# An 8-core Trainium2 kernel (selective scan, attention, quantised FFN): B broadcast by an fp32 matmul, C by DMA, silu from ScalarE's table, and matmuls of zeros between TensorE's own

## The chip, the cores and the metric

The kernel runs on all 8 cores of one Trainium2 chip. Two cores share one image of four; each does the whole image (the second one turned by 180 degrees) and writes half of it. The metric is the device time of the slowest core in microseconds (us), the median of several executions.

## The reference, cut to what matters

Input is `x` (4, 96, 64, 64). First comes a Mamba-like layer on 8x8 windows of the image, then a sparse 25x25 convolution on four channels, then two layers of linear attention and an FFN with values rounded to fp8. The change touches only the first layer:

```python
x_act = jax.nn.silu(x_norm)                      # per image and channel
h = h + _ss2d(_ln(h, ln1_g, ln1_b), ...)         # h: 8x8 windows, 96 channels

xz = xh @ in_proj_w                              # 96 -> 2*192
xc, z = jnp.split(xz, 2, axis=-1)
xc = conv 3x3, one filter per channel
xc = jax.nn.silu(xc + conv_b)
xs = 4 directions of xc (rows, columns, both reversed)
x_dbl = jnp.einsum('bkdl,kcd->bkcl', xs, x_proj_w)   # -> 6 ranks, 16 B rows, 16 C rows
delta = jax.nn.softplus(dts @ dt_w + dt_b)
h = h * exp(delta * A) + (delta * u) * B         # 192 channels x 16 states, 64 tokens
y = sum over the states of h * C
y = _ln(y, outnorm_g, outnorm_b) * jax.nn.silu(z)
return y @ out_proj_w
```

## The kernel before

**Tiles and loops.** `space_block` cuts the image into 8 chunks of T = 512 tokens (eight windows of 64). A chunk goes through 32 steps `(k, n)`: direction k of 4, and a pair n of states (n on partitions 0 to 63, n + 8 on 64 to 127). The 192 channels are three tiles of 64 channels. In a step, VectorE (DVE) multiplies `drive` = `dd` (delta * u) times B, which stands in a PSUM bank, `b_bank` (L748, two instructions, the second one counted by the semaphore `driven`), and runs the scan `hs` (L761, two instructions). GpSimd (POOL) multiplies `hs` by C (L852), TensorE (PE) adds the result to `y_a` and `y_b` (`add`, L425, three steps behind, `LAG`), and ScalarE (ACT) makes `decay` = exp(A * delta) for the step after (`decays`, L579, a ring of 2).

**B and C.** One row of `rows` must stand on 64 partitions. PE does this by a matmul with a selection matrix `sel_b`: `choose_b` (L411) into `b_bank`, and L394 into `c_bank`, from where ACT copies it to `c_all` (`copy_c`, L586, a ring of 3). `rows` holds the fp32 values as three bf16 parts, made by ACT, DVE and POOL (L625, L780, L628, L890) and put in place by DMA (`copy_rows`). PE gives out its next L394 only after ACT has copied the bank (`c_copied`).

**Work beside the steps.** The work for the chunks before and after is put into steps by `STEPS_OF`: `("prep", CONV_A)` in steps 1, 2, 3 of PE means three of the nine conv taps each. `prep` is the layer norm (MEAN, VAR), conv, projections (RANK, PROJ) and gates; `dt` makes delta in six units; `post` is the norm and the projection at the end of a chunk. `run` has each engine do its part of a step (`main`) and then what stands beside it. All this work has one PSUM bank, `work`, so each use waits for the last reader of the one ahead (`take_bank`). Ahead of the steps `START` does the first chunk's preparation, with nothing beside it.

**Silu.** ACT's loaded table has exp and ln. So `silu` copies the bank to `pre`, forms 1 / (1 + exp(-x)) in `sig` by Exp, Ln, Exp (L600 to L605), and POOL multiplies the two into `xs` or `gate` (L877, L884, L868).

**Queues.** Each engine works in its written order. All DMAs are issued by the SP queue, in order: after `copy_unit(c, v)` the delta unit v stands in `dd` for its direction.

Of the kernel before, what the change touches and what calls it, by code (L numbers as in the profile page):

```python
# [1 line left out]

# [4 lines left out]
F32 = mybir.dt.float32  # L7
BF16 = mybir.dt.bfloat16
# [11 lines left out]
PS = 8  # L20
# [22 lines left out]
CRING = 3  # L43
# [40 lines left out]
        ("prep", RANK): (18,), ("prep", PROJ): (19,), ("dt", 0): (20,), ("dt", 1): (22,),  # L84
# [5 lines left out]
        ("prep", RANK): (18,), ("prep", PROJ): (19, 20), ("dt", 0): (21,), ("dt", 1): (23,),  # L90
# [3 lines left out]
        ("dt", 0): (None,), ("dt", 1): (None,), ("post", 0): (6,), ("post", 1): (10,), ("prep", PROJ): (19,),  # L94
# [3 lines left out]
        ("dt", 2): (1, 1, 2, 3), ("prep", CONV_A): (5, 5), ("dt", 3): (6, 6, 7, 8), ("dt", 4): (9, 9, 10, 11),  # L98
        ("post", 1): (12, 13), ("prep", CONV_B): (15, 15), ("dt", 5): (16, 16, 17, 18),
        ("prep", PROJ): (21,), ("dt", 0): (22, 22, 23, 24), ("dt", 1): (24, 24, 25, 26), ("prep", GATE_A): (27,),  # L100
        ("prep", GATE_B): (28,), ("prep", VAR): (30,),
# [3 lines left out]
                        key=lambda place: place[0]) for engine, places in STEPS_OF.items()}  # L105

# [4 lines left out]
def chunk_of(c, what, n):  # L111

    if what == "post":
        return c - 1
    if what == "dt":
        return c + 1 if n < 2 else c
    return c + 2 if n in (MEAN, VAR) else c + 1


def space_block(nc, d, image, chunks):  # L120

    with ExitStack() as ctx:
# [30 lines left out]
        pre = sb("pre", [128, 2, T])  # L153
        sig = sb("sig", [128, 2, T])
# [4 lines left out]
        parts = sb("parts", [128, 3, T], BF16)  # L159
        rows = sb("rows", [96, K, T], BF16)  # L160
# [8 lines left out]
        yln = sb("yln", [128, T])  # L169
# [3 lines left out]
        rest = yln  # L173
        ysq = pre
# [24 lines left out]
        c_bank = ps("c_bank", [128, T])  # L199
# [20 lines left out]
        rows_copied = [sem(f"rows_copied{k}") for k in range(K)]  # L220
# [4 lines left out]
        act_silu = lambda i: (7, 11, 18, 22)[i]  # L225
        ACT_RANK, ACT_HIGH, ACT_MID = 12, 13, 14
        PA = 22

        DVE_CENT, DVE_REST = 1, 2
        PD = DVE_REST  # L230

        POOL_PAD, POOL_LOW, POOL_GATES = 1, 6, 8
        pool_conv = lambda t: 1 + 2 * (t + 1)
        PP = POOL_GATES
# [7 lines left out]
        COPIES, ROWS = 4 * 16, 3 * 16  # L242
# [19 lines left out]
        def run(name, main, work_part):  # L262

            beside = PARTS[name]
            for what, c, n in START:
                for part in range(len(STEPS_OF[name].get((what, n), ()))):
                    work_part(what, c, n, part)
# [14 lines left out]
        def _(sp):  # L282
# [8 lines left out]
            for dst, src in ((w_proj_a[:, :, :, :], d["w_proj"][0:DA]), (w_proj_b[0:DB, :, :, :], d["w_proj"][DA:DN]),  # L291
                             (w_proj_b[DB:128, :, :, :], d["w_proj"][DA:DN]), (one_row[:, :], d["one_row"]),
                             (w_dt[:, :, :], d["w_dt"]), (a_neg[:, :, :, :], d["a_logs"]), (sel_b[:, :, :], d["sel_b"]),
# [26 lines left out]
            def copy_rows(c, directions):  # L320

                sp.wait_ge(prep_pool, at(c, PP, POOL_LOW))
                sp.sem_inc(unit_seen, 1)
                for k in directions:
                    if c:
                        sp.wait_ge(c_ready, at(c - 1, NS, NPAIRS * (k + 1)))
                    for part in range(3):
                        sp.dma_start(rows[32 * part:32 * part + 32, k, :],
                                     parts[32 * k:32 * k + 32, part, :]).then_inc(rows_copied[k], 16)
# [20 lines left out]
            load_prep(1)  # L350
            sp.wait_ge(field_cleared, 16)
            copy_rows(0, (0,))
            copy_unit(0, 0)
            copy_unit(0, 1)
            copy_rows(0, (1, 2, 3))
            load_prep(2)
            for c in range(chunks):
                for v in range(2, NV):
                    copy_unit(c, v)
                if c + 1 < chunks:  # L360
                    copy_rows(c + 1, (0, 1))
                    copy_unit(c + 1, 0)
                    copy_rows(c + 1, (2,))
                    copy_unit(c + 1, 1)
                if c + 3 < chunks:
                    load_prep(c + 3)
                if c:
                    store(c - 1)
                    load_post(c)
                if c + 1 < chunks:  # L370
                    copy_rows(c + 1, (3,))
# [4 lines left out]
        def _(pe):  # L376
            pe.wait_ge(const_first, 16 * NFIRST)
# [5 lines left out]
            def main(c, s):  # L383
# [4 lines left out]
                k, n = STEPS[s]  # L388
# [3 lines left out]
                if s or c:  # L392
                    pe.wait_ge(c_copied, at(c, NS, s))
# [11 lines left out]
            def choose_b(c, s):  # L405
# [3 lines left out]
                if n == 0:  # L409
                    pe.wait_ge(rows_copied[k], at(c, ROWS, ROWS))  # L410
# [1123 lines left out]
```

## Time and profile before

| | |
|---|---|
| median of 3 executions | 1626.65 us (1626.09 to 1628.1) |
| profiled execution | 1625.25 us, of which span of the slowest core (7) 1623.5 us |
| spans of the eight cores | 1615.9 to 1623.5 us |
| start, ahead of the first `drive` of core 7 | 0 to 81.3 us |
| the 256 steps | 81.3 to 1430.8 us |
| last chunk's `post` | to 1461.7 us |
| convolution, attention and FFN | to 1623.5 us |
| busy over the span | PE 75%, DVE 87%, ACT 62%, POOL 78% |
| mean granted TensorE clock | 0.79 of 2.4 GHz |

The granted clock is either 1.0 (2.4 GHz) or 0.5 (1.2 GHz) in a short stretch, and a mean over both in a longer one. Times of the trace are those of core 7. A fp32 matmul shows as two records (two "x"), a bf16 one as one.

### The profile page before, as it was taken

To read this page: it belongs to the slowest core of one execution; us is meant where nothing else is said; L and a number is where in the kernel's file an instruction comes from. 1 tells how busy PE (TensorE), PEld (TensorE's weight loads), DVE (VectorE), ACT (ScalarE), POOL (GpSimd) and SP (SyncE) were. 2 spreads that over 40 slices of the span, in tenths; PEclk is the share of its full clock that TensorE was granted. 3 is DMA by queue.
4 is the path that set the end of the run, shared out by engine and by line. 5 is a ranking of instruction groups with operands and counts; after the bars stand their busy time and mean duration, and the time that the engine had idled before them with its cause. 6 is when DMAs were issued, how large, how long until landed. Compare 5 with 4: busy or idle time off the path is not lost. (4 is left out here: it accounts for less than half of the span.)

```text
span 1623.5 us, 12406 instructions; the slowest of 8 cores (1615.9 to 1623.5 us)
## 1 busy us (share of the span) xinstructions
PE 1218.7 (75%) x3330; PEld 327.2 (20%) x3330; DVE 1416.4 (87%) x1266; ACT 1006.0 (62%) x1703; POOL 1267.0 (78%) x573
## 2 busy tenths in 40 slices
PE   4677778877877787877877788778877676662986
PEld 1122112211221121211221122112211111110432
DVE  2199999999999999999999999999999999934374
ACT  3476667666566757675766666667676665422583
POOL 3289998989799989988898888998989888631352
PEclk9678768886888678877987788877886876765997
DMA  5212121212112212121121212121212121002000
GB/s 143 57 36 52 31 55 34 52 26 59 35 33 48 46 28 52 26 59 39 29 49 31 67 27 52 32 55 34 52 26 59 34 41 38 1 5 56 1 1 20
DMA packets 28544, 65.72 MB, mean 40 GB/s; under 512 B 7701, under 2 KB 12153, under 8 KB 28346
## 3 DMA queue, kind: packets, MB, share of 16 engines
q1 hardware_dynamic: 28474, 64.93, 17.5%
q8 instruction: 27, 0.44, 0.1%
q14 instruction: 43, 0.35, 0.1%
HBM read 8.81 MB, written 2.55 MB: 7 GB/s over the span
## 5 line engine op out<-in xcount | busy, mean ns | idle before, releaser
L852 POOL TENSOR_TENSOR hs<-hs,c_all 128x1536 f32<-128x1536 f32 x256 | 882.7, 3448 | 160.3 <-DVE hs L761 142.3
L761 DVE TENSOR_TENSOR_SCAN hs<-decay,drive 128x1024 f32<-128x1024 f32 (+1 forms) x512 | 866.6, 1731 | 0.8 <-ACT decay L579 0.8
L579 ACT ACTIVATE decay<-dd,a_neg 128x504 f32<-128x504 f32 x768 | 491.9, 703 | 309.4 <-DVE hs L761 309.0
L748 DVE TENSOR_TENSOR drive<-dd,b_bank 128x1024 f32<-128x1024 f32 (+1 forms) x512 | 461.0, 944 | 16.5 <-PE b_bank L411 16.0
L425 PE MATMUL y_a<-hs,fold 128*64 128x512 f32 x1024 | 356.2, 782 | 4.3 <-POOL hs L852 3.9
L411 PE MATMUL b_bank<-rows,sel_b 96*128 96x512 bf16 x256 | 119.4, 467 | 233.7 <-DVE drive L748 231.2
L425 PE MATMUL y_b<-hs,fold 128*64 128x512 f32 x512 | 186.1, 816 | 0.0
L394 PE MATMUL c_bank<-rows,sel_b 96*128 96x512 bf16 x256 | 117.7, 460 | 68.3 <-ACT c_all L586 65.5
L586 ACT ACTIVATE c_all<-c_bank 128x512 f32<-128x512 f32 x256 | 147.6, 576 | 16.8 <-PE c_bank L394 16.6
L466 PE MATMUL work<-pad,w_tap 97*128 97x512 f32 x270 | 155.2, 722 | 2.9 <-POOL pad L861 2.9
L411 PEld LDWEIGHTS b_bank<-rows,sel_b 96*128 96x128 bf16 x256 | 25.3, 99 | 525.8 <-DVE drive L748 452.9
L425 PEld LDWEIGHTS y_a<-hs,fold 128*64 128x64 f32 x1024 | 58.8, 157 | 119.7 <-issue 106.5
L466 PEld LDWEIGHTS work<-pad,w_tap 97*128 97x128 f32 x270 | 62.1, 231 | 65.3 <-issue 64.1
L425 PEld LDWEIGHTS y_b<-hs,fold 128*64 128x64 f32 x512 | 48.2, 181 | 110.6 <-issue 108.6
L498 PE MATMUL work<-dts,w_dt 32*128 32x512 f32 (+1 forms) x96 | 68.2, 797 | 2.7 <-DVE yln L780 1.5
L394 PEld LDWEIGHTS c_bank<-rows,sel_b 96*128 96x128 bf16 x256 | 25.9, 101 | 213.9 <-ACT c_all L586 144.3
L649 ACT ACTIVATE ex<-work 128x512 f32<-128x512 f32 x48 | 28.4, 592 | 58.8 <-PE work L498 32.8
L898 POOL TENSOR_TENSOR low<-low,ex 128x512 f32<-128x512 f32 x46 | 58.3, 1268 | 1.0
L906 POOL TENSOR_TENSOR stage<-stage,xs 128x512 f32<-128x512 f32 x46 | 58.7, 1275 | 0.0
L903 POOL TENSOR_TENSOR stage<-stage,low 128x512 f32<-128x512 f32 x46 | 58.5, 1272 | 0.0
L900 POOL TENSOR_TENSOR stage<-lg,stage 128x512 f32<-128x512 f32 x46 | 58.4, 1270 | 0.0
L1369 POOL TENSOR_TENSOR xa<-xa,tok_rs 96x512 f32<-96x512 f32 x16 | 20.7, 1297 | 44.3 <-ACT tok_rs L1298 44.3
(182 smaller groups left out, 1121.5 us busy)
## 6 DMA issues: line engine op xcount, KB each, us to landing
dd<-stage SPq DMA_DIRECT2D x192, 256.0 KB, 4.4
rows<-parts SPq DMA_DIRECT2D x96, 32.0 KB, 1.9
image<-in_x SPq DMA_DIRECT2D x4, 384.0 KB, 7.4
act_scratch<-hs SPq DMA_DIRECT2D x1, 1536.0 KB, 7.9
hact<-act_scratch SPq DMA_DIRECT2D x8, 192.0 KB, 2.6
hprep<-act_scratch SPq DMA_DIRECT2D x7, 192.0 KB, 2.4
strips<-field_scratch SPq DMA_DIRECT2D x4, 286.0 KB, 5.3
tokens_out<-tok_out SPq DMA_DIRECT2D x4, 192.0 KB, 2.2
```

The lines of the kernel that those rows point to most:

```text
L394: pe.matmul(c_bank[:, :], sel_b[:, NPAIRS + n, :], rows[:, k, :], start=True, stop=True).then_inc(c_ready, 1)
L411: pe.matmul(b_bank[:, :], sel_b[:, n, :], rows[:, k, :], start=True, stop=True).then_inc(b_ready, 1)
L425: return pe.matmul(dst, fold[:, :], src, start=s < 1 + (t == TILES - 1), stop=t < TILES - 1 and s == NS - 1, skip_group_check=True)
L466: i = pe.matmul(bank[:, :], w_tap[:, t, m, :], pad[:, :, m // 3:m // 3 + PS, m % 3:m % 3 + PS], start=m == 0, stop=m == 8)
L498: pe.matmul(work[:, :], w_dt[ranks, v, :], dts[ranks, :], start=True, stop=True).then_inc(dt_full, 1)
L579: i = act.activation(dst[:, :, lo:hi], src[:, :, lo:hi], ACT.Exp, scale=a_neg[:, k, t, n:n + 1])
L586: act.activation(c_all[:, at(c, NS, s) % CRING, :], c_bank[:, :], ACT.Copy).then_inc(c_copied, 1)
L748: dve.tensor_tensor(drive[:, tiles, :], dd[:, place_no(c, k) % PLACES, tiles, 1, :], b_bank[:, :].rearrange("p (o t) -> p o t", o=1).broad ...
L761: dve.tensor_tensor_scan(dst, dec, drv, 0.0, ALU.mult, ALU.add).then_inc(scan_done, 1)
L852: pool.tensor_tensor(r, r, c_all[:, at(c, NS, s) % CRING, :].rearrange("p (o t) -> p o t", o=1).broadcast_to([128, TILES, T]), ALU.mult).t ...
L903: pool.tensor_tensor(tile[:, 0, :], tile[:, 0, :], low[:, n % 2, :], ALU.add).then_inc(dt_pool, 1)
L906: pool.tensor_tensor(tile[:, 1, :], tile[:, 0, :], xs[:, c % 2, 2 if kind else k % 2, :], ALU.mult).then_inc(dt_pool, 1)
```

## The change

Four edits in `space_block`, and nothing in the part behind it.

1. **B.** `choose_b` takes one fp32 matmul of 32 rows from `proj`, the projection as ACT copies it from `work`, in place of a bf16 one of 96 rows. The splitting into parts and `copy_rows` are gone, with DVE's L780, and there are two buffers of `proj`, one per chunk.
2. **C.** `store_c` writes `proj` to DRAM once for a chunk. `load_c`, once a step, brings two rows from there, each to 64 partitions, straight into `c_all`, a ring of 4 now. PE's L394, ACT's L586 and their waits are gone. SP's order is now written by the steps too (`"sync"` in `STEPS_OF`): a `load_c` in each, and the other DMAs behind certain ones.
3. **Silu.** ACT loads the table with silu, writes `xs` (two instructions, by rows and by columns) or `gate` (one) from the bank, and loads the exp and ln table again. POOL's multiplications are gone. RANK and PROJ stand a step earlier on PE.
4. **Zeros.** `fill` adds bf16 matmuls 128x512 of zeros into the bank `spare` at the head of a PE step: as many as bring the step's passes of 512 columns (`OWN` 10 on the mean for B and the adds, `COLUMNS` for the work beside) up to `KEEP` = 19. That is 9 in a step with nothing beside, 5 with one fp32 matmul, 1 with two, none in conv steps; 153 in the 32 steps.

```diff
-CRING = 3
+CRING = 4
-        ("prep", RANK): (18,), ("prep", PROJ): (19,), ("dt", 0): (20,), ("dt", 1): (22,),
+        ("prep", RANK): (17,), ("prep", PROJ): (18,), ("dt", 0): (20,), ("dt", 1): (22,),
+    "sync": {
+        ("late", 0): (3,), ("prep", MEAN): (4,), ("dt", 2): (7,), ("dt", 3): (12,), ("dt", 4): (15,), ("dt", 5): (22,),
+        ("prep", PROJ): (23,), ("dt", 0): (28,), ("dt", 1): (30,),
+    },
+OWN, KEEP = 10.0, 19.0
+COLUMNS = {("prep", MEAN): 4, ("prep", VAR): 4, ("prep", CONV_A): 12, ("prep", CONV_B): 12, ("prep", RANK): 8, ("prep", PROJ): 8,
+           ("prep", GATE_A): 4, ("prep", GATE_B): 4, ("post", JOIN): 4, ("post", 0): 8, ("post", 1): 8, ("post", 2): 12}
+BESIDE = [sum(COLUMNS.get((what, n), 4) for step, what, n, part in PARTS["tensor"] if step == s) for s in range(NS)]
+FILL = [max(0, math.ceil(KEEP - OWN - beside)) for beside in BESIDE]
...
+            def store_c(c):
+
+                sp.wait_ge(prep_act, at(c, PA, ACT_PROJ))
+                if c >= 2:
+                    sp.wait_ge(weighted, at(c - 2, NS, NS))
+                sp.dma_start(d["crow"][c % 2], proj[:, c % 2, :]).then_inc(crow_out, 16)
+
+            def load_c(c, s):
+
+                k, n = STEPS[s]
+                slot, turn = at(c, NS, s) % CRING, at(c, NS, s) // CRING
+                if turn:
+                    sp.wait_ge(weighted, at(c, NS, s - CRING + 1))
+                if s == 0:
+                    sp.wait_ge(crow_out, 16 * (c + 1))
+                for half in range(2):
+                    row = 32 * k + N + half * NPAIRS + n
+                    sp.dma_start(c_all[half * DB:(half + 1) * DB, slot, :],
+                                 d["crow"][c % 2, row:row + 1, :].broadcast_to([DB, T])).then_inc(c_loaded[slot], 16)
...
-                if s or c:
-                    pe.wait_ge(c_copied, at(c, NS, s))
-                pe.matmul(c_bank[:, :], sel_b[:, NPAIRS + n, :], rows[:, k, :], start=True, stop=True).then_inc(c_ready, 1)
+                fill(FILL[s])
...
+            def fill(n):
+
+                for _ in range(n):
+                    pe.matmul(spare[:, :], nothing(128), nothing(T), start=True, stop=True)
+
             def choose_b(c, s):
                 k, n = STEPS[s]
                 if s or c:
                     pe.wait_ge(driven, at(c, NS, s))
-                if n == 0:
-                    pe.wait_ge(rows_copied[k], at(c, ROWS, ROWS))
-                pe.matmul(b_bank[:, :], sel_b[:, n, :], rows[:, k, :], start=True, stop=True).then_inc(b_ready, 1)
+                if s == 0:
+                    pe.wait_ge(prep_act, at(c, PA, ACT_PROJ))
+                ranks = slice(32 * k, 32 * k + 32)
+                pe.matmul(b_bank[:, :], sel[ranks, n, :], proj[ranks, c % 2, :], start=True, stop=True).then_inc(b_ready, 1)
...
-                act.activation(pre[0:m, t, :], bank[0:m, :], ACT.Copy).then_inc(prep_act, 1)
-                act.activation(sig[0:m, t, :], bank[0:m, :], ACT.Exp, scale=-1.0).then_inc(prep_act, 1)
-                act.wait_ge(prep_act, at(c, PA, act_silu(i) - 2))
-                act.activation(sig[0:m, t, :], sig[0:m, t, :], ACT.Ln, bias=1.0).then_inc(prep_act, 1)
-                act.wait_ge(prep_act, at(c, PA, act_silu(i) - 1))
-                act.activation(sig[0:m, t, :], sig[0:m, t, :], ACT.Exp, scale=-1.0).then_inc(prep_act, 1)
+                if c >= 2:
+                    act.wait_ge(*((dt_pool, at(c - 2, NV * DT_POOL, NV * DT_POOL)) if i < 2 else
+                                  (post_pool, at(c - 2, GATED, GATED))))
+                act.preload_act_table_set("silu_and_others")
+                if i < 2:
+                    by_rows, by_cols = (slice(0, DB), slice(DB, 128)) if t else (slice(0, 128), slice(0, 128))
+                    act.activation(xs[by_rows, c % 2, 2 * t, :], bank[by_rows, :], ACT.Silu).then_inc(prep_act, 1)
+                    act.activation(xs[by_cols, c % 2, 1 + t, :].rearrange("p (w j i) -> p w i j", w=NP, j=PS),
+                                   bank[by_cols, :].rearrange("p (w i j) -> p w i j", w=NP, i=PS), ACT.Silu).then_inc(prep_act, 1)
+                else:
+                    act.activation(gate[0:m, c % 2, t, :], bank[0:m, :], ACT.Silu).then_inc(prep_act, 1)
+                act.preload_act_table_set("natural_log_exp_and_others")
```

How the rows of PE move, in the steps 25 and 26 of a chunk, from the B of step 26 to the adds behind MEAN. Before (L411 is B, L394 is C, L474 the gate's matmul, L453 that of MEAN):

```order
L411 MATMUL b_bank<-rows,sel_b 128x512
L474 MATMUL work<-pad,w_aug 64x512
L394 MATMUL c_bank<-rows,sel_b 128x512
L425 MATMUL y_a<-hs,fold 64x512 x2
L425 MATMUL y_b<-hs,fold 64x512 x2
L411 MATMUL b_bank<-rows,sel_b 128x512
L453 MATMUL work<-hprep,mean_c 96x512
L394 MATMUL c_bank<-rows,sel_b 128x512
```

And with the change, in the same place:

```order
L427 MATMUL b_bank<-proj,sel 128x512
L490 MATMUL work<-pad,w_aug 64x512
L418 MATMUL spare<-zeros 128x512 x5
L441 MATMUL y_a<-hs,fold 64x512 x2
L441 MATMUL y_b<-hs,fold 64x512 x2
L427 MATMUL b_bank<-proj,sel 128x512
L469 MATMUL work<-hprep,mean_c 96x512
L418 MATMUL spare<-zeros 128x512 x9
```

The matmul of C is gone, and zeros stand where it stood; the order of all the others is as it was, and so is what stands between a B and the next one.

ACT's rows in steps 24 to 26, from the `decay` of step 25 to that of step 27, before:

```order
L579 ACTIVATE decay<-dd,a_neg 128x8x63 x3
L586 ACTIVATE c_all<-c_bank 128x512
L600 ACTIVATE pre<-work 128x512
L601 ACTIVATE sig<-work 128x512
L603 ACTIVATE sig<-sig 128x512
L605 ACTIVATE sig<-sig 128x512
L579 ACTIVATE decay<-dd,a_neg 128x8x63 x3
L586 ACTIVATE c_all<-c_bank 128x512
```

The gate's second half follows in the same form. With the change, both halves:

```order
L594 ACTIVATE decay<-dd,a_neg 128x8x63 x3
L606 ACT_TABLE_LOAD
L613 ACTIVATE gate<-work 128x512
L614 ACT_TABLE_LOAD
L594 ACTIVATE decay<-dd,a_neg 128x8x63 x3
L606 ACT_TABLE_LOAD
L613 ACTIVATE gate<-work 64x512
L614 ACT_TABLE_LOAD
L594 ACTIVATE decay<-dd,a_neg 128x8x63 x6
```

The copy of C and three of silu's four activations are gone between two `decay` groups; two table loads stand around each silu.

## Rows read from the trace of the kernel before

**Rows 1.** The page: busy time and share of the span, by engine.
```profile
PE 1218.7 (75%) x3330; PEld 327.2 (20%) x3330; DVE 1416.4 (87%) x1266; ACT 1006.0 (62%) x1703; POOL 1267.0 (78%) x573
```

**Rows 2.** Waits of DVE, 110 to 1400 us: total, times, longest (us).
```profile
DVE drive L748 <- PE b_bank L411: 12.6, 7, 2.0
DVE hprep L766 <- PE work L453: 12.4, 6, 2.2
DVE y L786 <- PE work L510: 6.8, 6, 1.5
```

**Rows 3.** Windows, all steps: length; busy PE, PEld, DVE, ACT, POOL; clock, DMA share, GB/s.
```profile
81.00:1432.00 1351.00, 1047.14 (x2804) 261.78 (x2802) 1317.10 (x1072) 886.09 (x1516) 1187.99 (x510) 0.79 0.18 40
```

**Rows 4.** Timeline, 783 to 797 us: start, busy us, engine and line, idle before.
```profile
787.80 0.39 PE L394 MATMUL c_bank<-rows,sel_b 96*128 96x512 bf16 x1 [1.69 <-ACT c_all L586]
...
789.54 3.39 DVE L761 TENSOR_TENSOR_SCAN hs<-decay,drive 128x1024 f32<-128x1024 f32 x2
...
790.59 0.61 PE L411 MATMUL b_bank<-rows,sel_b 96*128 96x512 bf16 x1
...
790.99 1.90 PE L509 MATMUL work<-y,mean_d 128*128 128x512 f32 x2
...
792.82 1.12 PE L510 MATMUL work<-y,mean_d 64*128 64x512 f32 x2
...
793.98 0.69 DVE L786 TENSOR_TENSOR y<-y,work 128x512 f32<-128x512 f32 x1 [1.04 <-PE work L510]
```

**Rows 5.** Timeline at the clock of 1.0, 832 to 842.5 us.
```profile
831.63 1.79 DVE L748 TENSOR_TENSOR drive<-dd,b_bank 128x1024 f32<-128x1024 f32 x2
...
833.16 1.08 PE L425 MATMUL y_a<-hs,fold 128*64 128x512 f32 x4
...
834.07 1.03 PE L425 MATMUL y_b<-hs,fold 128*64 128x512 f32 x4
...
836.65 1.79 DVE L748 TENSOR_TENSOR drive<-dd,b_bank 128x1024 f32<-128x1024 f32 x2
...
838.50 0.39 PE L411 MATMUL b_bank<-rows,sel_b 96*128 96x512 bf16 x1 [1.85 <-DVE drive L748]
...
840.19 1.69 PE L425 MATMUL y_a<-hs,fold 128*64 128x512 f32 x4
```

**Rows 6.** Timeline, 853 to 864 us.
```profile
858.57 0.39 PE L411 MATMUL b_bank<-rows,sel_b 96*128 96x512 bf16 x1 [1.07 <-DVE drive L748]
...
861.73 0.66 DVE L780 TENSOR_TENSOR yln<-work,parts 128x512 f32<-128x512 f32 x1
...
862.32 1.81 DVE L748 TENSOR_TENSOR drive<-dd,b_bank 128x1024 f32<-128x1024 f32 x2
```

**Rows 7.** Windows, attention and FFN, all eight cores busy with them; columns as in rows 3.
```profile
1500.00:1560.00 60.00, 53.96 (x212) 24.70 (x211) 32.11 (x59) 41.17 (x63) 24.00 (x22) 0.97 0.00 1
```

**Rows 8.** Timeline of ACT, 13 to 24.5 us.
```profile
14.86 1.28 ACT L546 ACT_TABLE_LOAD   x1
16.16 5.75 ACT L546 ACTIVATE hs<-image,shift,scale 96x512 f32<-96x512 f32 x8
```

**Rows 9.** The page's groups: busy us, mean ns of one, idle before.
```profile
L852 POOL TENSOR_TENSOR hs<-hs,c_all 128x1536 f32<-128x1536 f32 x256 | 882.7, 3448 | 160.3 <-DVE hs L761 142.3
L579 ACT ACTIVATE decay<-dd,a_neg 128x504 f32<-128x504 f32 x768 | 491.9, 703 | 309.4 <-DVE hs L761 309.0
```

**Rows 10.** DMA issues: count, KB each, us from issue to landing.
```profile
dd<-stage SPq DMA_DIRECT2D x192, 256.0 KB, 4.4
```

**Rows 11.** Timeline of the start.
```profile
40.04 7.92 PE L466 MATMUL c_bank<-pad,w_tap 97*128 97x512 f32 x18
...
53.24 1.94 PE L485 MATMUL c_bank<-xs,w_proj_a 128*32 128x512 f32 x8 [5.28 <-POOL xs L884]
...
81.30 1.83 DVE L748 TENSOR_TENSOR drive<-dd,b_bank 128x1024 f32<-128x1024 f32 x2 [3.36 <-PE b_bank L411]
...
83.97 3.40 DVE L761 TENSOR_TENSOR_SCAN hs<-decay,drive 128x1024 f32<-128x1024 f32 x2 [0.84 <-ACT decay L579]
```

More of the change, by code:

```diff
@@ L1 @@
 from contextlib import ExitStack
+import math
 import numpy as np
@@ L111, in chunk_of @@
 def chunk_of(c, what, n):
-    if what == "post":
-        return c - 1
+    if what in ("post", "late"):
+        return c - 1 - (what == "late")
     if what == "dt":
@@ L253, in bank_of @@
         def bank_of(c, n):
-            return c_bank if c == 0 and n in (CONV_B, RANK) else work
+            return spare if c == 0 and n in (CONV_B, RANK) else work
         def unit_ready(e, c, k):
@@ L260, in unit_ready, with run @@
                 e.wait_ge(copied[v], at(c, COPIES, COPIES))
-        def run(name, main, work_part):
+        def run(name, main, work_part, start=START):
             beside = PARTS[name]
-            for what, c, n in START:
+            for what, c, n in start:
                 for part in range(len(STEPS_OF[name].get((what, n), ()))):
@@ L349, in _, with main, work_part @@
             load_post(0)
[L350 to L371, printed above, removed]
+            def main(c, s):
+                if s is not None:
+                    load_c(c, s)
+            def work_part(what, c, n, part):
+                if what == "late":
+                    store(c)
+                    load_post(c + 1)
+                elif what == "dt":
+                    copy_unit(c, n)
+                elif n == MEAN:
+                    load_prep(c)
+                else:
+                    store_c(c)
+            run("sync", main, work_part, start=[("prep", 1, MEAN), ("prep", 0, PROJ), ("dt", 0, 0), ("dt", 0, 1)])
+            if chunks > 1:
+                store(chunks - 2)
+                load_post(chunks - 1)
             store(chunks - 1)
@@ L619, in prep @@
                     silu(c, n - CONV_A if n <= CONV_B else 2 + n - GATE_A)
-                elif n == PROJ and part == 0:
+                elif n == PROJ:
                     act.wait_ge(prep_full, at(c, USES, PROJ + 1))
-                    if c:
-                        for k in range(K):
-                            act.wait_ge(rows_copied[k], at(c - 1, ROWS, ROWS))
-                    act.activation(parts[:, 0, :], work[:, :], ACT.Copy).then_inc(prep_act, 1)
-                elif n == PROJ:
-                    act.wait_ge(prep_dve, at(c, PD, DVE_REST))
-                    act.activation(parts[:, 1, :], rest[:, :], ACT.Copy).then_inc(prep_act, 1)
+                    if c >= 2:
+                        act.wait_ge(b_ready, at(c - 2, NS, NS))
+                        act.wait_ge(crow_out, 16 * (c - 1))
+                    act.activation(proj[:, c % 2, :], work[:, :], ACT.Copy).then_inc(prep_act, 1)
                 else:
@@ L1404, in layout @@
     twice = lambda a: np.concatenate([a[DA:], a[DA:]], 0)
[L1406 to L1411 removed]
+    sel = np.zeros((K, 32, NPAIRS, 128), np.float32)
+    for n in range(NPAIRS):
+        sel[:, n, n, :DB] = 1
+        sel[:, NPAIRS + n, n, DB:] = 1
+    sel = sel.reshape(128, NPAIRS, 128)
     proj = np.zeros((DN, K, 2, 32), np.float32)
```

138 lines of the change are left out of this document (34 added, 104 removed).

## The prediction

> **What bounds the kernel now.** I read the page first, then the waits of DVE, then the windows over the 256 steps, then two stretches of the timeline. The page has DVE at 87% of the span, ahead of POOL at 78% and PE at 75% [rows 1]; over the steps alone DVE is busy 1317.1 of 1351 us, 97.5% [rows 3]. So DVE is the bound there, and nothing but its own work and its waits can move the steps. A step without a wait takes 836.65 - 831.63 = 5.02 us [rows 5]. DVE's idle time is 1351 - 1317.1 = 33.9 us, and the waits name nearly all of it: 12.6 us for B, 12.4 us for the matmul of MEAN, 6.8 us for the first of `post`, together 31.8 us in 110 to 1400 us, all for PE [rows 2]. PE isn't short of time on the average, but it is late in places.
>
> Why it is late can be read in [rows 4]. L394 waits 1.69 us for ACT to copy C out of the bank; then everything behind it runs late, and at half clock: the B matmul takes 0.61 us there against 0.39 [rows 4, 6], and from L509 to L510, one fp32 matmul of 512 columns, pass 792.82 - 790.99 = 1.83 us, where at the full clock y_a to y_b takes 834.07 - 833.16 = 0.91 [rows 4, 5]. DVE then waits 1.04 us for `post` [rows 4]. The granted clock over the steps is 0.79 [rows 3], so a bit over 40% of the time is at 1.2 GHz. What goes ahead of a fall: PE stood idle 1.85 us up to 838.50 and at 840.19 the adds take 1.69 us in place of 1.08 [rows 5]. An idle time of 1.07 us at 858.57 was followed by no slower B: 0.39 [rows 6].
>
> **The change on PE.** It takes out the wait for C's copy and one pass of 512 columns a step, and makes B four passes instead of one. Own work is then 10 passes a step (B 4, y_a 4, y_b 4 in every second step), the work beside is 160 passes in 32 steps (the sum of `BESIDE`), the zeros are 153. Sum: 320 + 160 + 153 = 633 passes a chunk, 19.8 a step. A pass at the full clock is 7.92 us / 36 = 0.22 us (18 records, two passes each) [rows 11]. I give a bf16 pass of zeros the same; no row has one. PE then needs 633 x 0.22 = 139.3 us a chunk at the full clock, 4.35 us of a 5.02 us step, and twice that at half clock, where PE would be the bound by far.
>
> Does the clock hold? With 9 zeros a step PE works 4.3 us (even step: 17 passes are 3.7 us) and then waits for `driven`; the longest wait is about 5.02 - 3.7 = 1.3 us. That lies between the 1.07 us that cost nothing and the 1.85 us that came before a fall, nearer the first. In attention, with all eight cores busy, PE was busy 53.96 of 60 us and the granted clock was 0.97 [rows 7]. And it corrects itself: at half clock PE has no idle time at all. So I take a clock of 0.95 or more. Whether zeros count as work for the clock no row shows. That is the largest unknown, and it has a rival below.
>
> The Trainium skill speaks against such filling in "TensorE: Matmul & The Clock Gate", Part 1: once three cores of a die run dense matmuls, a peak-current limiter holds the die at 13/16 of the clock, though all-zero operands don't trip it. By it, if it tripped, a pass would be 0.27 us and a chunk 171 us, and the sum would be about 1648. Here the trace doesn't agree so far: the 0.97 of [rows 7] is above it.
>
> What a clock that holds is worth. B: `driven` comes 1.8 us into the step, B is 0.91 us later at 2.7 us (1.83 us at half clock), and is wanted at 5.02; cover 2.3 us, and what stands in front of it (zeros and adds, at most 9 + 8 passes, 3.7 us after the side work) starts early enough. MEAN: 2.7 + 0.9 = 3.6 us, DVE comes at 5.02. `post` 0: 2.7 + 2 x 0.91 + 0.1 = 4.6 us, cover 0.4 us. So all three waits of [rows 2] close; I take 28 of 31.8 us, since a fall now and then costs something. Bounds: 0 (the clock falls as often as now) and 33.9 (all idle time of [rows 3]).
>
> **DVE.** L780 goes: from 861.73 to the next drive at 862.32 are 0.59 us [rows 6], seven times within the steps: 4.1 us.
>
> **ACT.** Out go 32 copies of C a chunk and of each silu the copy and three functions; in come 8 table loads, 1.30 us each from start to the next activation (14.86 to 16.16) [rows 8]. Between 24 and 26 ACT has most. Count from the start T24 of DVE's step 24: a `decay` group is 3 x 0.70 = 2.1 us [rows 9] and wanted 6.7 us after its slot is free. GATE_A's matmul is there at T24 + 3.6, load 1.3, silu 0.6, load 1.3: T24 + 6.8; decay of 26 to T25 + 3.9; load, silu, load: T26 + 2.1; decay of 27 to T26 + 4.2, wanted at T27 + 1.7. Cover 2.5 us, so it costs nothing; without cover it would be 3.2 us for a gate. The MEAN matmul, which waits for GATE_B's silu through the bank, has it at T26 + 0.8, ahead of 2.7.
>
> The Trainium skill, "ScalarE: Activation LUTs", What ACT_TABLE_LOAD costs, adds a drain of about 1.38 us to each switch. By it decay of 27 would come at T27 + 4.3, 2.6 us late, and the sum would be some 20 us higher. In the trace the next activation starts 0.02 us behind the end of the load.
>
> **POOL and DMA.** POOL loses 7 multiplications of about 1.2 us a chunk; it stands idle 160 us before L852 [rows 9], so this is off the path. `load_c` for step s goes out when product s - 4 is done and is needed three products later, 3 x 3.45 = 10.3 us [rows 9]; a 256 KB copy lands in 4.4 us [rows 10], and C's two of 128 KB, behind a unit's four, in some 8 us at worst. SP is blocked at a `copy_unit` by POOL's last part of that unit, which stands right behind the product that the `load_c` ahead of it waited for. Cost nothing; if that cover were gone, POOL would have six states to fall back on before DVE waits. 256 KB a step is as much again as the units' 6 MB a chunk in 32 steps, so the DMA share goes from 0.18 [rows 3] to about 0.4.
>
> **The start.** No splitting into parts, and POOL's two products after CONV_B are gone. The conv ends at 47.96 us; load and two silus make RANK start at 50.6, not 53.24 [rows 11]: 2.6 us. PROJ's bank is free after one copy, another 0.8 us. The gates in `START` give back most: each has a table load before its silu, and the bank is free only after it, not after Exp: MEAN of chunk 1 comes 1.8 us earlier instead of 3.4. B by fp32 costs 1.2 us at half clock, so the first drive is 0.6 us earlier than 81.30. The first scan, 0.84 us late for its decay today [rows 11], gains 1.5 us. Bounds 0 to 3.
>
> **Sum.** 28 + 4.1 + 1.5 = 33.6 us. Profiled execution 1625.25 - 33.6 = 1591.7 us. The median of the runs is 1.4 us above the profiled one: 1593.
>
> **Rivals.**
> - *The clock does not hold, and PE becomes the bound (slower).* Zeros may not count, or the granted clock falls under load. A chunk now takes (1430.8 - 81.3) / 8 = 168.7 us. PE needs 139.3 / clock: it decides from 139.3 / 168.7, a mean clock of 0.83 downwards. At today's 0.79 [rows 3] a chunk is 176.3 us, 8 x 7.6 = 61 us more: 1687. For it: zeros are in no row, and 633 passes leave 13% of air. Against: [rows 7]. Nearer to the border it costs less: at a mean of 0.81 a chunk is 172 us and the time about 1652. The limiter of the Trainium skill ("TensorE: Matmul & The Clock Gate", Part 1) would be one way into this mild end; I count it in this rival's chance.
> - *It holds in part.* Falls still come in even steps (1.3 us of waiting against the 1.07 and 1.85 of [rows 5, 6]), each makes PE catch up through zeros it can't leave out, half of the 31.8 us stays: 1626.65 - 16 - 5.6 + 1 = 1606.
> - *ACT is late.* If a switch costs 1.4 us more than [rows 8] show, a gate makes DVE wait about 2.6 us in 7 chunks: 1593 + 18 = 1611. Against: the 0.02 us.
> - *Nothing comes of it.* DVE's waits are a matter of order, and the longer B and the zeros ahead of the adds make as much waiting as the clock saves: 1626 within 3. Against: the stalls of [rows 4] are built of half-clock matmuls and the wait for C's copy, both gone.
>
> **How the numbers follow.** Forecast 0.62; in part 0.14; PE the bound 0.15; ACT 0.03; nothing 0.06. The likeliest is 1593, its own range 1586 (all of 33.9, 4.1 and 3 are 41 us) to 1600. The 8 in 10 reach over the partial case and ACT's: 1586 to 1618. A difference under 0.2% (3.3 us) is what a measurement of this kernel can't tell from none. Faster: 0.62 + 0.14 + 0.03 = 0.79; same 0.04; slower 0.15 + 0.02 = 0.17.
>
> **What would show it.** Granted clock of the steps 0.95 or more; waits of DVE for PE in 110 to 1400 us under 5 us in all; step 5.02 us as now; PE busy about 85% in the steps; table loads 1.28 us, ACT's decay never waited for; DMA share near 0.4 and no wait of POOL for a DMA. Wrong would make it: B waits of 0.3 us or more in many steps (PE bound), records of zeros longer than 0.22 us from start to start, or DVE's 3.38 us scan grown under the DMA's writes.

## The result, and the profile after

The changed kernel takes 1702.95 us (1702.11 to 1708.84), the kernel before 1627.38 us beside it on the same chip: ratio 1.0463 (95% interval 1.0428 to 1.0497). It is 4.6% slower, where 1593 us had been forecast. In the profiled execution the slowest core (3) has a span of 1700.1 us and the other cores 1681.2 to 1699.9 us. Some runs were slower because the cores of one die had a lower clock, and times and ratios below leave them out; so experiment 4 has 1600.7 us, and the 1611 us that an expectation names for it is the median of all its runs.

The page of the changed kernel: the busy line answers to [rows 1], the groups to [rows 9], the last line is the DMA issue of C (KB each, median us to landing).

```profile
PE 1492.2 (88%) x4554; PEld 442.5 (26%) x4554; DVE 1416.6 (83%) x1258; ACT 924.1 (54%) x1423; POOL 1198.5 (70%) x518
...
L846 POOL TENSOR_TENSOR hs<-hs,c_all 128x1536 f32<-128x1536 f32 x256 | 882.6, 3448 | 300.2 <-DVE hs L767 300.2
...
L594 ACT ACTIVATE decay<-dd,a_neg 128x504 f32<-128x504 f32 x768 | 491.2, 704 | 395.5 <-DVE hs L767 395.2
L754 DVE TENSOR_TENSOR drive<-dd,b_bank 128x1024 f32<-128x1024 f32 (+1 forms) x512 | 462.3, 948 | 102.7 <-PE b_bank L427 102.6
...
L418 PE MATMUL spare<-zeros 128*128 128x512 bf16 x1224 | 330.4, 410 | 0.0
...
L606 ACT ACT_TABLE_LOAD x32 | 41.1, 1283 | 27.6 <-PE work L482 22.9
...
c_all<-crow_scratch SPq DMA_DIRECT2D x512, 128.0 KB, 3.0
```

DVE works as long as before but waits 102.6 us ahead of `drive` for B, and the two big groups of POOL and ACT wait for DVE. So the loss is in one wait. The waits of DVE from 110 to 1500 us (us in total, times, longest), which answer to [rows 2], say the same:

```profile
DVE drive L754 <- PE b_bank L427: 92.2, 47, 5.7
DVE y L780 <- PE work L526: 7.9, 5, 2.2
DVE hprep L772 <- PE work L469: 5.5, 5, 1.1
```

The 12.6 us for B have become 92.2, and all three together have gone from 31.8 to 105.6. The windows (columns: PE, PEld, DVE, ACT, POOL busy, granted clock, DMA share, GB/s), of all the steps and of two stretches of 5 us:

```profile
81.00:1500.00 1419.00, 1308.99 (x3993) 373.40 (x3991) 1307.79 (x1058) 795.82 (x1234) 1121.97 (x458) 0.90 0.31 84
805.00:810.00 5.00, 5.00 (x6) 1.58 (x6) 5.00 (x5) 2.42 (x4) 3.43 (x2) 0.50 0.36 125
825.00:830.00 5.00, 5.00 (x21) 1.34 (x17) 2.65 (x3) 4.96 (x6) 2.38 (x1) 1.00 0.99 239
```

DVE's idle time in the steps is 1419 - 1307.8 = 111.2 us, against 33.9 by [rows 3]. The 77 us more are the whole loss (75.6 us). PE is busy 92% at a clock of 0.90. The clock rose from 0.79, and the kernel got slower all the same. How, the timeline of the changed kernel shows (start us, us, engine, line, operation, and in brackets the idle time before and what ended it):

```profile
800.08 1.08 PE L441 MATMUL y_a<-hs,fold 128*64 128x512 f32 x4
...
803.57 1.23 PE L427 MATMUL b_bank<-proj,sel 32*128 32x512 f32 x2 [2.41 <-DVE drive L754]
804.73 5.49 PE L482 MATMUL work<-pad,w_tap 97*128 97x512 f32 x6
...
812.56 1.12 PE L427 MATMUL b_bank<-proj,sel 32*128 32x512 f32 x2
...
813.72 1.83 DVE L754 TENSOR_TENSOR drive<-dd,b_bank 128x1024 f32<-128x1024 f32 x2 [1.88 <-PE b_bank L427]
...
818.48 2.84 PE L482 MATMUL work<-pad,w_tap 97*128 97x512 f32 x6
...
821.25 1.07 PE L519 MATMUL y_b<-y,fold 64*64 64x512 f32 x2
822.25 2.14 PE L418 MATMUL spare<-zeros 128*128 128x512 bf16 x9
824.32 1.08 PE L441 MATMUL y_a<-hs,fold 128*64 128x512 f32 x4
825.23 1.03 PE L441 MATMUL y_b<-hs,fold 128*64 128x512 f32 x4
826.19 1.12 PE L427 MATMUL b_bank<-proj,sel 32*128 32x512 f32 x2
...
827.35 1.83 DVE L754 TENSOR_TENSOR drive<-dd,b_bank 128x1024 f32<-128x1024 f32 x2 [3.48 <-PE b_bank L427]
```

Two things go wrong in a row. Between the B at 799.02 and the next there are only 8 passes, so PE stands idle 2.41 us, the clock is at 1.2 GHz in 805 to 810, and three taps of the conv take 5.49 us instead of 2.84. DVE then waits 1.88 us. Then, between the B at 817.43 and that at 826.19, there stand 37 passes: taps, the join, nine zeros and the adds. They take 8.76 us in a step of 5.02, at the full clock, and DVE waits 3.48 us.

The reason can be counted in the code. A pass is one run of 512 columns through the array; an fp32 matmul takes four, a bf16 one takes one. After `choose_b(s + 1)` come the side work of step s, then `fill(FILL[s + 1])` at the head of the next step, then the adds, then the next B. `FILL[s + 1]` is counted for the side work of step s + 1, which stands behind that B. So the zeros for an empty step stand in the stretch of the heavy one ahead of it, and the light stretch gets none. Between two Bs stand, B included, 8, 24, 20, 37, 13, 13, 25, 17, 17, 29, 8, 24, 20, 33, ... passes. 5.02 us at the full clock hold 22.8, at 0.22 us each. The second 17 has four passes that `COLUMNS` doesn't know, a matmul of `xs` that `add` puts in (L445). And a dt matmul that runs at the same time as B fills nothing, and isn't in these counts:

```profile
738.17 0.69 PE L427 MATMUL b_bank<-proj,sel 32*128 32x512 f32 x1
...
738.18 0.69 PE L514 MATMUL work<-dts,w_dt 32*128 32x512 f32 x1
```

The two start 0.01 us apart; each uses 32 of the array's 128 rows. So it is in four of the six dt units of a chunk; the two of 64 rows run behind B (848.88 after 847.82). `COLUMNS.get(..., 4)` counts each of the six as four passes beside.

### The profile page after: what moved, and what is told of

Read it like the earlier page. It is cut to its first block and busy times, and to the rows that moved or that the text cites. A ratio compares the mean times of both kernels' runs of the same rounds, so it can differ in the third digit from the quotient of the medians.

```text
span 1700.1 us, 14599 instructions; the slowest of 8 cores (1681.2 to 1700.1 us)
## 1 busy us (share of the span) xinstructions
PE 1492.2 (88%) x4554; PEld 442.5 (26%) x4554; DVE 1416.6 (83%) x1258; ACT 924.1 (54%) x1423; POOL 1198.5 (70%) x518
## 5 line engine op out<-in xcount | busy, mean ns | idle before, releaser
L754 DVE TENSOR_TENSOR drive<-dd,b_bank 128x1024 f32<-128x1024 f32 (+1 forms) x512 | 462.3, 948 | 102.7 <-PE b_bank L427 102.6
L427 PE MATMUL b_bank<-proj,sel 32*128 32x512 f32 x512 | 304.3, 675 | 107.2 <-DVE drive L754 107.1
L418 PE MATMUL spare<-zeros 128*128 128x512 bf16 x1224 | 330.4, 410 | 0.0
L441 PE MATMUL y_a<-hs,fold 128*64 128x512 f32 x1024 | 293.1, 653 | 0.4 <-ACT y L672 0.4
L418 PEld LDWEIGHTS spare<-zeros 128*128 128x128 bf16 x1224 | 115.3, 104 | 288.4 <-issue 198.7
L482 PE MATMUL work<-pad,w_tap 97*128 97x512 f32 x270 | 166.9, 767 | 2.9 <-POOL pad L855 2.9
L427 PEld LDWEIGHTS b_bank<-proj,sel 32*128 32x128 f32 x512 | 77.7, 189 | 332.5 <-DVE drive L754 235.4
L441 PE MATMUL y_b<-hs,fold 128*64 128x512 f32 x512 | 138.4, 620 | 0.0
L441 PEld LDWEIGHTS y_a<-hs,fold 128*64 128x64 f32 x1024 | 53.6, 142 | 146.8 <-issue 127.8
L441 PEld LDWEIGHTS y_b<-hs,fold 128*64 128x64 f32 x512 | 38.7, 145 | 82.4 <-issue 82.4
L514 PE MATMUL work<-dts,w_dt 32*128 32x512 f32 (+1 forms) x96 | 54.9, 652 | 1.9 <-ACT stage L656 1.2
```

The costliest lines, as they stand in the source:

```text
L418: pe.matmul(spare[:, :], nothing(128), nothing(T), start=True, stop=True)
L427: pe.matmul(b_bank[:, :], sel[ranks, n, :], proj[ranks, c % 2, :], start=True, stop=True).then_inc(b_ready, 1)
L441: return pe.matmul(dst, fold[:, :], src, start=s < 1 + (t == TILES - 1), stop=t < TILES - 1 and s == NS - 1, skip_group_check=True)
L482: i = pe.matmul(bank[:, :], w_tap[:, t, m, :], pad[:, :, m // 3:m // 3 + PS, m % 3:m % 3 + PS], start=m == 0, stop=m == 8)
L754: dve.tensor_tensor(drive[:, tiles, :], dd[:, place_no(c, k) % PLACES, tiles, 1, :], b_bank[:, :].rearrange("p (o t) -> p o t", o=1).broad ...
```

## The experiments

Ratios are to the kernel before, with 95% intervals. "Moved" is short for zeros in the stretch for which they are counted.

**1. No zeros.** The first question was which of the two edits on PE costs the time: the zeros, or B by fp32.

```diff
-                fill(FILL[s])
+                fill(0)
```

> The changed kernel with no matmul of zeros; all else as changed. Theory Z (the zeros cost the time: they stand at the head of the step behind the one whose light work they were counted for, so they come between two B matmuls on top of the conv taps and make 29 to 33 passes of 512 columns in a 5.02 us step): without them PE has 480 passes a chunk in place of 633, B is in time, and the time falls to 1600 to 1625 us, with waits of DVE for B under 25 us in 110 to 1500 us. Rival F (B by fp32 is what costs: at half clock its four passes take 1.8 us between the drive and B, and a clock that zeros no longer hold makes that more frequent): 1660 us or more, waits for B 60 us or more. Rival D (C by DMA or the table loads cost it): 1680 us or more, waits of DVE not for PE.

Measured: 1683.85 us, ratio 1.0356 (1.0337 to 1.0374). The windows over the steps and the longest wait of DVE:

```profile
81.00:1430.00 1349.00, 1146.56 (x2696) 288.79 (x2696) 1256.06 (x1018) 775.34 (x1205) 1085.82 (x448) 0.77 0.32 86
```

```profile
DVE drive L754 <- PE b_bank L427: 62.8, 42, 4.1
```

The zeros do lift the clock: without them it is 0.77, not 0.90. But most of the loss is there without a single zero. With the 21.7 us ahead of `post` 0 and 4.2 for MEAN the waits for PE are 88.7 us, 57 more than the 31.8 before, and the time is some 57 us longer. It comes with the fp32 B, as experiment 4 confirms. A step then has 10 + 5 = 15 passes of PE, 6.6 us at 1.2 GHz (0.44 us each), against 5.02; before it had 13, which take 5.7. The zeros in the place where the change puts them add another 19 us.

**2. Zeros moved.** Same number of zeros, one stretch earlier.

```diff
-                fill(FILL[s])
+                fill(FILL[(s - 1) % NS])
```

> The same number of zeros (153 a chunk), each group one step later, so that they stand between the same two B matmuls as the work beside that they were counted for; no stretch between two B then has over 24 passes and none but one under 17. Theory Z: waits for B fall from 92 to under 25 us, the granted clock of the steps rises from 0.90 to 0.95 or more, time 1590 to 1620 us. Rival S (the sum of passes is too large for PE wherever they stand): within 15 us of the 1703 us of the changed kernel. Rival F: as S, since B takes as long.

Measured: 1621.85 us, ratio 0.9950 (0.9917 to 0.9983), clock 0.94 in the steps, each a little short of what was expected. DVE's wait for B falls to

```profile
DVE drive L754 <- PE b_bank L427: 26.2, 21, 1.9
```

The place of the zeros, and nothing else, is worth 81 us. The stretches now have 13 to 28 passes instead of 8 to 37. One of 28 is left because the join stands in it beside three taps.

**3. Fewer zeros, in their old place.**

```diff
-OWN, KEEP = 10.0, 19.0
+OWN, KEEP = 10.0, 14.0
```

> KEEP 14 in place of 19: 4 zeros in steps with nothing beside and none in others, at the head of the step as in the changed kernel. Theory Z: the excess over a full step shrinks from 9 to 4 passes, time between that without zeros and 1703, near 1630 us; clock near 0.83. Rival F: 1670 us or more, as the clock falls more often.

Measured: 1695.05 us, ratio 1.0437 (1.0414 to 1.0461), clock 0.82. With 44 zeros a chunk instead of 153 it is 8 us faster than the changed kernel and 11 slower than with none, far from the 1630 us expected. The light stretches still have 8 passes and one heavy one has 32. That it is these four zeros behind the conv that cost the 11 us is likely, not shown.

**4. B in one bf16 pass, no zeros.** This and the next two leave out exactness: B is rounded to bf16, by one more ACT copy a chunk.

```diff
-                fill(FILL[s])
+                fill(0)
...
-                pe.matmul(b_bank[:, :], sel[ranks, n, :], proj[ranks, c % 2, :], start=True, stop=True).then_inc(b_ready, 1)
+                pe.matmul(b_bank[:, :], sel16[ranks, n, :], proj16[ranks, c % 2, :], start=True, stop=True).then_inc(b_ready, 1)
```

> No zeros, and B by one bf16 pass from a bf16 copy of the projection and of the selection (B is rounded to bf16, the precision of the reference is left). Against the kernel with no zeros it tells the price of the fp32 B alone. Theory Z: the fp32 B costs little, this is 0 to 12 us faster than with no zeros. Rival F: it is 40 us or more faster than with no zeros, under 1620 us.

Measured: 1600.7 us, ratio 0.9842 (0.9821 to 0.9863). Against experiment 1 three passes a step are worth 83 us. The clock is lower than before, and still DVE hardly waits:

```profile
81.00:1430.00 1349.00, 1034.51 (x2567) 248.01 (x2567) 1314.56 (x1069) 806.78 (x1254) 1131.51 (x462) 0.74 0.33 89
```

```profile
DVE drive L757 <- PE b_bank L428: 8.7, 8, 1.9
```

So with a B of one pass, as the kernel before has it, the rest of the change (C by DMA and its matmul gone, silu from the table, no splitting) brings 1626.4 - 1600.7 = 25.7 us together. It is the shortest time of all, though with a rounded B.

**5 and 6. Short B with zeros, moved and in place.** Experiment 5 is 4 with `fill(FILL[(s - 1) % NS])`, experiment 6 is 4 with `fill(FILL[s])`.

> Zeros one step later as in the kernel that measured 1622, and B by one bf16 pass (B rounded to bf16). It has 537 passes a chunk, PE is far from full. Theory Z now (two causes, each enough to be seen: the load between two B, and the clock): waits for B close, clock 0.90 or more, 1590 to 1600 us. Rival (zeros have nothing left to give once B is short): the same as 1611 of bf16 without zeros, within 5 us.

> The changed kernel with its zeros where it has them, but B by one bf16 pass (B rounded to bf16): the misplaced zeros alone. Theory Z as first stated (the place of the zeros costs by itself): 1630 us or more, waits for B above 30 us. Against it: they cost only together with the fp32 B, and here the fullest stretch of 30 passes is caught up; then 1595 to 1611 us.

Measured: moved 1603.95 us, 0.9872 (0.9841 to 0.9902), clock 0.91; in place 1613.45 us, 0.9919 (0.9899 to 0.9938), clock 0.92, DVE's wait for B 22.2 us. Both expectations missed: experiment 5 fell between its two, and 6, expected at 1630 or more for misplaced zeros alone, came out near its second. With a short B, zeros gain nothing: in place they cost 13 us against none, moved 3 us, which the intervals don't tell from nothing. The six times together:

| us | no zeros | in place | moved |
|---|---|---|---|
| B by fp32, four passes | 1683.85 | 1702.95 | 1621.85 |
| B by bf16, one pass | 1600.7 | 1613.45 | 1603.95 |
| difference | 83 | 90 | 18 |

The place of the zeros is worth 9.5 us with a short B and 81 with a long one, and the long B costs 90 us over misplaced zeros and 18 over moved ones. So it is neither alone: misplaced zeros hurt most where PE has no slack to catch up with. It also shows that a mean clock says little: the lowest, 0.74 in experiment 4, goes with the shortest time.

**7. B by DMA as well.** PE gives up B altogether, a ring of four in SBUF takes its place, and there are no zeros.

```diff
+                    sp.dma_start(b_all[half * DB:(half + 1) * DB, slot, :],
+                                 d["crow"][c % 2, row:row + 1, :].broadcast_to([DB, T])).then_inc(b_loaded[slot], 16)
...
-                dve.wait_ge(b_ready, at(c, NS, s + 1))
+                dve.wait_ge(b_loaded[at(c, NS, s) % BRING], 32 * (at(c, NS, s) // BRING + 1))
...
-                                      b_bank[:, :].rearrange("p (o t) -> p o t", o=1).broadcast_to(
+                                      b_all[:, at(c, NS, s) % BRING, :].rearrange("p (o t) -> p o t", o=1).broadcast_to(
```

> B comes like C, by DMA from the stored projection into a ring of 4 in SBUF, exact in fp32; no B matmul, no zeros, everything else as changed. PE has 352 passes a chunk (4.8 us a step even at half clock) and DVE waits for PE only in MEAN and post. If the load of PE between two B is the whole cause: 1590 to 1605 us with the clock at 0.7 or lower. Rival (the DMA's second 256 KB a step, or a drive that reads B from SBUF beside POOL, costs DVE): drive or scan rows longer than 1.80 and 3.39 us, or waits for DMA, 1630 us or more.

Measured: 2372.6 us, ratio 1.458. DVE waits for nobody; its own instruction grew. Timeline of this kernel:

```profile
905.95 5.04 DVE L759 TENSOR_TENSOR drive<-dd,b_all 128x1024 f32<-128x1024 f32 x2
...
906.11 4.33 POOL L851 TENSOR_TENSOR hs<-hs,c_all 128x1536 f32<-128x1536 f32 x1 [2.26 <-DVE hs L772]
...
914.22 5.03 DVE L759 TENSOR_TENSOR drive<-dd,b_all 128x1024 f32<-128x1024 f32 x2
```

`drive` takes 5.04 us instead of 1.80, and POOL's product beside it 4.33 instead of 3.45. A step is 914.22 - 905.95 = 8.27 us. It is neither SBUF nor the DMAs alone, for the first `drive`, with both inputs in SBUF, a DMA share of 0.92 (77 to 79 us) and POOL idle, takes as long as ever:

```profile
77.03 1.84 DVE L759 TENSOR_TENSOR drive<-dd,b_all 128x1024 f32<-128x1024 f32 x2 [0.96 <-DMA dd<-stage]
```

So a PSUM bank under B keeps DVE and POOL apart. The Trainium skill, "SBUF — State Buffer", Who interferes with whom, says that a DVE instruction with two inputs in SBUF contends with a GpSimd instruction that reads SBUF, and that the port pair they share is an exclusive lock. The trace agrees: 5.04 - 1.80 = 3.24 us is nearly POOL's 3.45, and 4.33 - 3.45 = 0.88 is nearly one of the two `drive` instructions (0.9).

**8. Moved, and dt counted as nothing.** The second miscount is mended too, for the four dt units beside B; the two of 64 rows now count as nothing although they do fill, so the stretches behind those have four zeros more than meant.

```diff
-BESIDE = [sum(COLUMNS.get((what, n), 4) for step, what, n, part in PARTS["tensor"] if step == s) for s in range(NS)]
+BESIDE = [sum(COLUMNS.get((what, n), 0) for step, what, n, part in PARTS["tensor"] if step == s) for s in range(NS)]
...
-                fill(FILL[s])
+                fill(FILL[(s - 1) % NS])
```

> Zeros one step later, B in fp32, and the six dt matmuls a chunk counted as no passes, because the trace of the changed kernel shows B and dt, on different rows of the array, running at the same time: 4 zeros more in each of six steps. If the gaps at dt are what lets the clock fall: clock up from 0.93 to 0.95 or more, 1600 to 1612 us. If PE is simply too full: 1622 to 1640 us.

Measured: 1608.95 us (1608.1 to 1611.7), ratio 0.9895 (0.9878 to 0.9913). This is the fastest kernel that computes all in full precision, 1.0% faster than the one before and 5.5% faster than the changed one. Windows and DVE's waits (110 to 1400 us):

```profile
81.00:1430.00 1349.00, 1262.85 (x4155) 378.56 (x4230) 1314.19 (x1067) 799.55 (x1241) 1130.19 (x461) 0.97 0.31 89
```

```profile
DVE y L780 <- PE work L526: 8.5, 7, 2.0
DVE drive L754 <- PE b_bank L427: 6.1, 9, 1.4
DVE hprep L772 <- PE work L469: 4.6, 4, 1.2
```

24 more zeros a chunk (177) give 13 us against experiment 2. Every stretch has 17 to 28 passes. The waits are 19.2 us, where [rows 2] had 31.8.

**9 and 10. More and fewer zeros on top of 8.** `KEEP` 21.0 (227 zeros a chunk), and `KEEP` 16.0 (110 zeros).

> The 1609 us kernel (zeros one step later, dt counted as no passes) with KEEP 21: two zeros more in light steps. A full step of 21 passes takes 4.6 us at the full clock. If the clock still is what is missing (0.97 there): 1600 to 1608 us. If PE is at its limit: waits for B grow again, 1612 to 1650 us.

> The same with KEEP 16: three zeros fewer in light steps. If what the zeros buy is the clock: it falls to about 0.88, waits for B come back, 1625 to 1660 us. If the load between two B matters more than the clock: within 5 us of 1609 us or faster.

Measured: `KEEP` 21 gives 1635.3 us, 1.0040 (1.0025 to 1.0056); `KEEP` 16 gives 1631.7 us, 1.0021 (1.0011 to 1.0031). The window of the first, and the waits of the second (110 to 1400 us):

```profile
81.00:1430.00 1349.00, 1311.18 (x4510) 407.53 (x4589) 1306.14 (x1057) 795.92 (x1233) 1121.39 (x458) 0.98 0.33 89
```

```profile
DVE drive L754 <- PE b_bank L427: 29.2, 23, 3.7
DVE hprep L772 <- PE work L469: 4.3, 3, 1.9
```

Both sides cost 23 to 26 us. With 21 PE is busy 97% at a clock of 0.98: no clock is left to gain, and PE itself is late; DVE's three waits for it are 39.5 us. With 16 the clock is 0.92, and DVE waits 29.2 us for B. So with an fp32 B and zeros placed so, the best amount lies between 16 and 21, and two or three passes a step beside it cost more than the whole gain.

**11. Twice two table loads.** Were the table loads hidden as deep as the prediction said? Two more stand ahead of each silu of kernel 8, 2.57 us.

```diff
+                act.preload_act_table_set("silu_and_others")
+                act.preload_act_table_set("natural_log_exp_and_others")
```

> The 1609 us kernel with two further table loads ahead of each silu, 2.6 us of ACT each time (work that computes nothing). In the start they lie on the path: three silus, some 5 to 8 us. Theory (the loads are hidden in the steps, cover 2.5 us at the gates as the prediction had it): nothing or 1 to 2 us a chunk more in the steps, 1614 to 1625 us. Rival (table loads are part of what the change costs, by way of the bank that PE waits for): 3 us or more per chunk and silu pair, over 1640 us.

Measured: 1675.34 us, ratio 1.0286 (1.0238 to 1.0334), 66 us above kernel 8 (59 in the profiled execution). Some 7 of them lie in the start (the first `drive` comes at 87.7 us). DVE's waits (110 to 1430 us):

```profile
DVE hs L769 <- ACT decay L594: 26.8, 14, 2.3
DVE y L782 <- PE work L526: 22.3, 7, 4.9
DVE hprep L774 <- PE work L469: 14.1, 6, 2.6
```

With 7.2 us for B they are 70.4 us, 51 more than in kernel 8. A `decay` is late in 14 places: by 2.3 us in the gates' steps (eight times) and by 1.4 us behind the conv's silu (six times). Through the one bank `work` the matmuls behind a silu are late too. One place of each:

```profile
750.93 3.40 DVE L769 TENSOR_TENSOR_SCAN hs<-decay,drive 128x1024 f32<-128x1024 f32 x2 [2.31 <-ACT decay L594]
```

```profile
813.30 1.12 PE L514 MATMUL work<-dts,w_dt 32*128 32x512 f32 x2 [0.92 <-ACT xs L612]
...
816.52 2.29 DVE L769 TENSOR_TENSOR_SCAN hs<-decay,drive 128x1024 f32<-128x1024 f32 x1 [1.38 <-ACT decay L594]
```

Kernel 8, with the loads as they stand, shows how little room there is. This is its steps 25 and 26, whose `drive` start at 709.80 and 714.82:

```profile
708.74 0.61 ACT L663 ACTIVATE low<-low 128x512 f32<-128x512 f32 x1
709.26 1.91 ACT L594 ACTIVATE decay<-dd,a_neg 128x504 f32<-128x504 f32 x3
711.19 1.28 ACT L606 ACT_TABLE_LOAD   x1
...
714.39 1.93 ACT L594 ACTIVATE decay<-dd,a_neg 128x504 f32<-128x504 f32 x3
...
716.53 3.39 DVE L767 TENSOR_TENSOR_SCAN hs<-decay,drive 128x1024 f32<-128x1024 f32 x2
```

ACT ends a dt unit's last function and the `decay` of step 25 before it can load the table for the gate, 6.4 us into step 24 (704.78). So the `decay` of step 26 ends at 716.32, only 0.2 us before its scan; 2.57 us more make it late by 2.4, and 2.31 were measured. The loads as they stand cost nothing that is seen, but there is next to no room for more.

**12. No zeros behind the conv and post 2.** The changed kernel, with none in three steps whose zeros stand in heavy stretches. It was to tell the heavy stretches from the light ones.

```diff
-FILL = [max(0, math.ceil(KEEP - OWN - beside)) for beside in BESIDE]
+FILL = [0 if s in (4, 14, 31) else max(0, math.ceil(KEEP - OWN - beside)) for s, beside in enumerate(BESIDE)]
```

> The changed kernel with its zeros left where they are, but none in steps 4, 14 and 31: 27 of 153 fewer, those that stand behind the conv taps and behind the last matmul of post. If the piled-up stretches of 29 to 33 passes cost the time by themselves: the waits of DVE after steps 4, 14 and 31 (24.3, 16.2 and 12.3 us in seven chunks) go, about 1650 us. If it is the light stretches that let the clock fall ahead of the conv: most waits stay, only earlier or later, 1675 us or more.

Measured: 1675.92 us, ratio 1.0289 (1.0259 to 1.0318), clock 0.89.

```profile
DVE drive L754 <- PE b_bank L427: 68.6, 42, 3.8
```

27 of the 81 us are the zeros in three of the heaviest stretches (37, 33 and 29 passes). The other 54 are left to the light ones, in which PE stands idle and behind which the conv ran at half the clock, and to the ones of 25 to 29 that stay; this run doesn't part the two.

## Why the prediction was wrong

**The step that failed** is "With 9 zeros a step PE works 4.3 us ... the longest wait is about 1.3 us", and with it "what stands in front of it (zeros and adds, at most 9 + 8 passes ...) starts early enough". I took the 19.8 passes of the mean for each step, although the order of `fill(FILL[s])`, `choose_b(s + 1)` and the side work was in the code; the description of the fourth edit counts by steps of the loop in the same way. Summed from B to B they are 8 to 37. So the idle time of PE was 2.41 us, more than the 1.85 us that came before a fall in [rows 5], and 37 passes stood in front of a B that has 22.8 passes' time. In the sum it is the term of 28 us: the three waits were to shrink from 31.8 us to about 4, and grew to 105.6. Experiment 2 moves the zeros by one stretch and gives back 81 of the 110 us between what was measured and what I forecast; experiment 8 gives 94.

- **Zeros count for the clock**: right, 0.77 without (experiment 1), 0.90 with, 0.97 with the order and the count mended (8). "0.95 or more" was wrong for the change as it is. By the Trainium skill ("TensorE: Matmul & The Clock Gate", Part 1) a limiter might have held the die at 13/16; no run shows it, for the mean is 0.98 or 0.99 with `KEEP` 21 on all cores.
- **The rivals.** "PE becomes the bound" has the right sign and the nearest number, 1687, but by luck: by its own sum a chunk at a clock of 0.90 takes PE 139.3 / 0.90 = 154.8 of 168.7 us, and nothing is lost above 0.83. "It holds in part" (PE catches up through zeros that it can't leave out) and "Nothing comes of it" (the longer B and the zeros ahead of the adds make waiting) name what happened, and both priced it too low, at 1606 and 1626, for neither counted from B to B.
- **The longer B** was costed by itself at 0.91 us a step against a cover of 2.3 us. The runs put it at 83 us without zeros (1 against 4), at 90 with the zeros in place and at 18 with them moved. Three passes more take what let PE catch up.
- **All three waits close**: wrong even in kernel 8. They go from 31.8 to 19.2 us; `post` 0, whose cover I gave as 0.4 us, has 8.5 of it (6.8 before). The term of 28 us was at best 12.6. With the forecast 4.1 for L780 and the start's 1.2 that makes 17.9, and kernel 8 is 17.5 us below the kernel before beside it (1626.4).
- **PE busy** was 92% in the steps, not 85%.
- **L780**: right, it is gone.
- **ACT**: the load takes 1.283 us, as [rows 8] had it, and in the changed kernel DVE never waits for `decay`. That it is free was right. The cover was not: the count let the gate's load start at T24 + 3.6, with nothing ahead of it, and gave the `decay` of 26 a cover of 2.8 us; it starts at T24 + 6.4, behind the functions of the second dt unit and the `decay` of 25, and 0.2 us is left (experiment 11). Two extra switches, one at each gate, are also more than the 2.5 us that the count gave the `decay` of 27, so the expectation of 1 to 2 us a chunk didn't follow from it.
- **C by DMA**: right. A load lands in 3.0 us, and in the steps POOL waits for DVE alone. The DMA share is 0.31, not 0.4.
- **The start**: on core 7 the first `drive` is at 80.1 us against 81.30, 1.2 us earlier where 0.6 was forecast for it, and the first scan no longer waits for its `decay`.
- **DVE**: 1.80 for `drive` and 3.39 for the scan are unchanged, so DMA writes don't slow it.

What stays open: whether the kernel before's own B, one exact pass over three bf16 parts, would keep most of experiment 4's gain beside C by DMA and the silu from the table (not tried); how the 54 us that experiment 12 leaves divide between the light stretches with the slower conv and the stretches of 25 to 29; and why the wait for `post` 0 is larger in kernel 8 than before.

## What to carry to other kernels

Count what an in-order engine does between two instructions that somebody waits for, as the queue has it, and not per step of the loop: the mean over a chunk hid stretches of 8 and 37 passes. Filler for the clock belongs in the light stretch, and more of it than PE can catch up with costs more than the clock gives; try its amount on both sides. Try the shorter instruction first: with a B of one pass no filler paid at all. A higher granted clock is not a faster kernel: look at the wait of the engine that sets the time.

## What the runs showed of the hardware that was not expected

- Matmuls on different rows of the array (a B on 32 rows, a dt on 32 others) run at the same time: both in 0.69 + 0.59 us from 738.17 to 739.30, where one after the other takes 1.12 each. Behind a B on 32 rows, a dt on 64 other rows didn't (847.82, then 848.88).
- A bf16 matmul of zeros, 512 columns, costs what a pass of fp32 does: nine in 2.07 us from start to next (739.23 to 741.30), 0.23 each.
- `drive` with both inputs in SBUF beside POOL's product: 5.04 us, against 1.80 with B in PSUM.
- With PE busy 97 to 98% of the steps on all eight cores at once, 227 of the 707 passes of a chunk zeros, the granted clock is 0.98 to 0.99 (experiment 9).
